# Adding expert groups pairwise on VectorE ahead of TensorE's folding matmuls in a fused RWKV and mixture-of-experts block

## Chip, core and metric

One core of one Trainium2 chip runs the whole program in one launch. The metric is device time in microseconds (us) of that core, from repeated runs; one execution was also recorded by the hardware profiler. Engines are named as in the profile: PE is TensorE (PEld its weight loads), DVE is VectorE, ACT is ScalarE, POOL is GpSimd, SP is SyncE, which here only issues DMAs.

## What is computed

The input is 4 sequences of 2048 tokens with 256 channels. The first half is an RWKV block (layer norm, time mixing with the `wkv` recurrence, a spiking unit, channel mixing, another spiking unit). The second half, the one that the change touches, is a mixture of 16 experts on 8 heads of 32 channels:

```python
h = x @ Wm + bm
t = h.reshape(bs * L_ * H, HD)
logits = t @ expert_emb
w = jax.nn.softmax(logits, axis=-1)
topw, topi = jax.lax.top_k(w, K)
hmid = jax.nn.gelu(jnp.einsum('td,edi->tei', t, W1) + b1, approximate=False)
eo = jnp.einsum('tei,eio->teo', hmid, W2) + b2
sel = jnp.take_along_axis(eo, topi[:, :, None], axis=1)
comb = (sel * topw[:, :, None]).sum(axis=1)
out = comb.reshape(bs, L_, d)
return out @ Wo + bo
```

All 16 experts are computed for every token and head; the weight is zero for the 14 that are not chosen. Everything is float32.

## The kernel before

The tokens are cut into 16 chunks of 128 tokens of each of the 4 sequences, 512 columns in all. A chunk n goes through four parts, which are Python generators of one body for each engine: `mix` (RWKV time mixing), `channel` (channel mixing, routing), `experts` with `second` (the two expert layers) and `tail` (the output projection, the last norm, the store). The parts of different chunks overlap: one pass of the main loop does `mix(n)`, `channel(n - 1)`, `experts(n - 2)` with `second(n - 2)`, and `tail(n - 3)`.

Each `yield "label"` names the step that follows it. `run(order, *parts)` walks a hand-written string of labels (`MERGED` for the loop of 13 passes, `FIRST`, `FILL1` and `FILL2` ahead of it, `DRAIN1`, `DRAIN2` and `TAIL` behind it) and lets the part whose next label it is go on. Every engine walks the same string and takes from it the steps that it has. So the string sets the order of each engine's queue, the DMA queue of SP among them; semaphores do the rest. No engine can overtake in its own queue.

The steps that matter here, by label:

- `l0` to `l63` (PE, line 1155): first expert layer, two matmuls for one expert and one pair of heads, into one of two buffers `hp`; `e0` to `e63` (ACT, line 584) apply the gelu and write `g`.
- `y0`, `y0_` to `y15`, `y15_` (PE, line 1177): second layer for a group of 4 experts, four 32-column matmuls side by side into one bank of `rp`; without `_` for the first head of the pair, with `_` for the second. 4 pairs of heads x 4 groups are 16 units.
- `c0`, `c0_` to `c15`, `c15_` (DVE, lines 987 and 991): read a bank of `rp`, add `b2`, multiply by the routing weight `wbs`, write slot `u % 8` of `cw`. There is one `rp`, so `y(u+1)` waits for `c(u)` and `y(u+1)_` for `c(u)_` (line 1169).
- `q0`, `q1` (PE, `combine`, line 1134): after units 7 and 15, `stack` (four 32x32 identities on top of each other) folds the four experts of a group to 32 rows, and PSUM adds up the 4 groups of a pair of heads: 16 matmuls. `cb0`, `cb1` (ACT) copy the result out; `out` (PE, line 1192) is the projection, `z` (DVE, line 998) its bias and statistics.
- `w0` to `w15` (SP, line 352): the routing weights of a unit, read back from `wd` in HBM; `ws` writes `wd`; `sp0`, `sp1` (line 326) spread the tokens over `ts`; `xl` loads `xt`.
- `gt` to `fl2` (DVE): gate, second spiking unit, two normalisations, and a test that branches to a slow path if any unit fires (`if_fires`, line 773; the slow path isn't taken in the profile); `kv` to `kv3` are the PE matmuls ahead of `gt`. `pq`, `nm`, `y` (DVE, lines 829 to 854) are the `wkv` recurrence, with a reciprocal of 128x1024 in `y`. `lg`, `rb`, `rc`, `rd` are the routing; `li`, `fl`, `d2`, `mx2` the first spiking unit and the input of `r2` (PE, line 1057).

Of the kernel before, what the change touches and what calls it, by code (L numbers as in the profile page):

```python
# [47 lines left out]
l62 l63 c13_ e62 e63 w14 y14_ li rd w15 c14 wT c14_ y15 wc ws sp1 y15_ c15 c15_ ft fl d2 mx2""".split()
# [10 lines left out]
w8 re ex2 l35 l36 ft2 pq e35 q0 cb0 l37 nm y8 e36 l38 c8 e37 l39 y8_ e38 l40 e39 c8_ fl2 l41 y9 w9 c9 y9_ xs w10
t4 e40 l42 e41 c9_ l43 yt e42 e43 pj pj_ th y l44 e44 l45 tl0 y10 c10 e45 y10_ l46 e46 l47 l48 e47 w11 tl1 l49  # L60
c10_ e48 e49 l50 lg e50 sp0 l51 y11 e51 c11 y11_ l52 ra rb u e52 y12 c11_ l53 e53 l54 l55 y12_ e54 l56 e55 e56
rc w12 l57 e57 u_ w13 l58 c12 l59 e58 y13 c12_ y13_ c13 e59 l60 c13_ l61 e60 y14 e61 l62 e62 l63 li y14_ e63 w14
rd sm1 c14 wT c14_ w15 wc ws y15 y15_ c15 ft c15_ fl d2 mx2 sp1""".split()
DRAIN1 = """l0 w0 l1 e0 w1 q1 l2 e1 l3 cb1 out e2 e3 l4 e4 l5 r2 l6 z r2_ e5 l7 e6 n5 e7 l8 rr y0 c0 y0_ e8 y1 c0_ y1_ l9 e9
# [1172 lines left out]
```

## Time and profile before

| | us |
|---|---|
| median of 3 runs | 2229.89 (2228.57 to 2231.21) |
| profiled execution, its own time | 2230.55 |
| its span, first to last instruction | 2228.8 |
| PE busy | 2089.2 (94%) |
| DVE busy | 1490.0 (67%) |
| ACT busy | 1478.4 (66%) |
| POOL busy | 209.4 (9%) |

Busy is the time in which an engine has at least one instruction of its own in work. The profiler follows matmuls as they are issued and models their ends, so four matmuls side by side in different columns of the array overlap in the record. An fp32 matmul appears as two records.

### The profile page before, as it was taken

To read this page: it belongs to the slowest core of one execution; us is meant where nothing else is said; L and a number is where in the kernel's file an instruction comes from. 1 tells how busy PE (TensorE), PEld (TensorE's weight loads), DVE (VectorE), ACT (ScalarE), POOL (GpSimd) and SP (SyncE) were. 2 spreads that over 40 slices of the span, in tenths; PEclk is the share of its full clock that TensorE was granted. 3 is DMA by queue.
4 is the path that set the end of the run, shared out by engine and by line. 5 is a ranking of instruction groups with operands and counts; after the bars stand their busy time and mean duration, and the time that the engine had idled before them with its cause. 6 is when DMAs were issued, how large, how long until landed. Compare 5 with 4: busy or idle time off the path is not lost. (4 is left out here: it accounts for less than half of the span.)

```text
span 2228.8 us, 31573 instructions
## 1 busy us (share of the span) xinstructions
PE 2089.2 (94%) x9824; PEld 936.3 (42%) x9824; DVE 1490.0 (67%) x2212; ACT 1478.4 (66%) x1518; POOL 209.4 (9%) x333
## 2 busy tenths in 40 slices
...
GB/s 107 10 38 94 76 125 79 109 111 84 120 75 136 76 110 103 89 127 80 131 83 104 109 76 136 76 115 97 95 118 85 128 85 107 105 89 120 104 153 93
DMA packets 119700, 220.27 MB, mean 99 GB/s; under 512 B 34496, under 2 KB 64064, under 8 KB 119616
## 3 DMA queue, kind: packets, MB, share of 16 engines
...
## 5 line engine op out<-in xcount | busy, mean ns | idle before, releaser
L584 ACT ACTIVATE g<-hp,b1t 128x1024 f32<-128x1024 f32 x1003 | 1066.5, 1113 | 455.9 <-PE hp L1155 416.9
L1155 PE MATMUL hp<-ts,w1s 128*128 128x512 f32 x2006 | 730.5, 473 | 31.2 <-ACT g L584 29.3
L1155 PEld LDWEIGHTS hp<-ts,w1s 128*128 128x128 f32 x2006 | 351.5, 189 | 402.4 <-ACT g L584 197.5
L1177 PE MATMUL rp<-g,w 128*32 128x512 f32 x4096 | 507.4, 600 | 3.8 <-DVE cw L987 2.4
L987 DVE SCALAR_TENSOR_TENSOR cw<-rp,b2t,wbs 128x512 f32<-128x512 f32 x256 | 191.5, 748 | 226.4 <-PE rp L1177 203.5
L1057 PE MATMUL mp<-s,fwk 128*128 128x512 f32 x512 | 246.4, 605 | 5.8 <-ACT c L557 2.3
L1097 PE MATMUL mp<-c,fwv 128*128 128x512 f32 x512 | 231.1, 595 | 1.2 <-ACT c L557 1.2
L991 DVE SCALAR_TENSOR_TENSOR cw<-rp,b2t,wbs 128x512 f32<-128x512 f32 x256 | 191.6, 748 | 35.9 <-PE rp L1177 23.6
L1177 PEld LDWEIGHTS rp<-g,w 128*32 128x32 f32 x4096 | 99.9, 108 | 234.7 <-issue 199.5
L1097 PEld LDWEIGHTS mp<-c,fwv 128*128 128x128 f32 x512 | 95.7, 189 | 112.2 <-issue 108.4
L1057 PEld LDWEIGHTS mp<-s,fwk 128*128 128x128 f32 x512 | 93.4, 190 | 117.0 <-issue 92.0
L1134 PE MATMUL rp<-cw,stack 128*32 128x512 f32 x1024 | 116.5, 595 | 1.0 <-DVE cw L991 1.0
L894 DVE COPY c<-last_v 128x8 f32<-128x8 f32 x16 | 2.8, 177 | 161.6 <-PE mp L1097 153.9
L845 DVE RECIPROCAL s<-s 128x1024 f32<-128x1024 f32 x16 | 104.7, 6544 | 0.0
L1057 PE MATMUL mp<-s,wo 128*128 128x512 f32 x128 | 66.8, 650 | 32.2 <-DVE last_y L854 22.2
L998 DVE TENSOR_TENSOR comb<-rp,bo_b 128x1024 f32<-128x1024 f32 x16 | 19.6, 1225 | 112.7 <-PE rp L1192 112.7
L557 ACT ACTIVATE c<-mp 128x1024 f32<-128x1024 f32 x64 | 65.6, 1025 | 42.7 <-PE mp L1057 42.4
L453 POOL TENSOR_TENSOR tiny_c<-rs,one 128x4 f32<-128x4 f32 x16 | 10.2, 636 | 874.5 <-DVE last_v L916 874.5
L887 DVE TENSOR_TENSOR c<-c 128x1024 f32<-128x1024 f32 x64 | 78.0, 1221 | 21.0 <-ACT c L557 20.4
L428 POOL TENSOR_TENSOR tiny_a<-mv_a,eps 128x4 f32<-128x4 f32 x16 | 3.2, 199 | 877.4 <-DVE mv_a L664 877.4
L1057 PE MATMUL mp<-s,fwr 128*128 128x512 f32 x128 | 62.7, 633 | 9.3 <-DVE s L879 9.3
L1057 PE MATMUL mp<-s,wk 128*128 128x512 f32 x128 | 64.5, 631 | 5.2 <-DVE s L809 3.6
...
## 6 DMA issues: line engine op xcount, KB each, us to landing
wbs<-wd SPq DMA_DIRECT2D x1024, 128.0 KB, 2.6
ts<-c SPq DMA_DIRECT2D x512, 64.0 KB, 2.0
...
```

The lines of the kernel that those rows point to most:

```text
L557: sc.activation(kk[r], mp[:, :, :], ACT.Relu).then_inc(s["relu"], 1)
L584: sc.activation(g[:, i % GS], (hidden3[i % 3] if last else hp[i % 2])[:, :, :], ACT.Gelu, bias=b1t[:, e:e + 1]).then_inc(s["g_ok"], 1)
L845: q.did(ve.reciprocal(DEN, DEN))
L887: ve.tensor_tensor(kk[r], kk[r], kk[r], ALU.mult).then_inc(s["sq"], 1)
L987: ve.scalar_tensor_tensor(cw[:, u % CW, 0], rp[:, 0, :], b2t[:, gg:gg + 1], wbs[:, i, 0], ALU.add, ALU.mult).then_inc(s["c_ok0"], 1)
L991: ve.scalar_tensor_tensor(cw[:, u % CW, 1], rp[:, 1, :], b2t[:, gg:gg + 1], wbs[:, i, 1], ALU.add, ALU.mult).then_inc(s["c_ok"], 1)
L998: ve.tensor_tensor(z, otok, bo_b[:, :].rearrange("p (o c) -> p o c", o=1).to_broadcast([P, B, C]), ALU.add).then_inc(s["fin"], 1)
L1057: t = te.matmul(mp[:, m, :], w[:, k, c:c + P], rhs[:, k, :], start=k == 0, stop=k == nk - 1)
L1097: t = te.matmul(mp[:, h, :], fwv[:, k, h * P:(h + 1) * P], kk[r][:, k % 2, :], start=k == 0, stop=k == FB - 1)
L1134: t = te.matmul(rp[HD * r:HD * r + HD, c, :], stack[:, :], cw[:, (r // 2) * NG + gg, r % 2, :], start=gg == 0, stop=gg == NG - 1)
L1155: t = te.matmul(into[:, h, :], w1s[:, e, :], ts[:, 2 * q + h, :], start=True, stop=True)
L1177: t = te.matmul(rp[HD * j:HD * j + HD, i, :], w2[:, EG * gg + j, :], g[:, (EG * u + j) % GS, i, :], start=True, stop=True)
```

## The change

Behind every second unit VectorE adds the slot of the unit to the slot of the unit before, in place (`a1`, `a3`, ... `a15`, each a 128x1024 fp32 add), after waiting for its own two writes. `combine` reads only the four even slots of its eight and waits for the fourth add of its half (`pair_ok`) instead of `c_ok0`. PE so issues 8 fold matmuls where it issued 16.

```diff
+    PAIRS = UNITS // 2
...
                     ve.scalar_tensor_tensor(cw[:, u % CW, 1], rp[:, 1, :], b2t[:, gg:gg + 1], wbs[:, i, 1],
                                             ALU.add, ALU.mult).then_inc(s["c_ok"], 1)
+                    if u % 2:
+                        yield f"a{u}"
+                        dve.wait_ge(s["c_ok0"], m * UNITS + u + 1)
+                        dve.wait_ge(s["c_ok"], m * UNITS + u + 1)
+                        ve.tensor_tensor(cw[:, u % CW - 1], cw[:, u % CW - 1], cw[:, u % CW], ALU.add).then_inc(s["pair_ok"], 1)
...
             def combine(m, c):
 
-                pe.wait_ge(s["c_ok0"], m * UNITS + CW * c + CW)
                 pe.wait_ge(s["c_ok"], m * UNITS + CW * c + CW)
-                for gg in range(NG):
+                pe.wait_ge(s["pair_ok"], m * PAIRS + CW // 2 * (c + 1))
+                for gg in range(0, NG, 2):
                     for r in range(4):
                         t = te.matmul(rp[HD * r:HD * r + HD, c, :], stack[:, :], cw[:, (r // 2) * NG + gg, r % 2, :],
-                                      start=gg == 0, stop=gg == NG - 1)
+                                      start=gg == 0, stop=gg == NG - 2)
```

In `FILL2`, `DRAIN1` and `DRAIN2` the adds are put in and nothing else moves. `MERGED` is a new string. Its start and the piece from `ft2` to `lg`, before and in the change (the steps of all engines):

```diff
-MERGED = """l0 l1 e0 q1 l2 e1 cb1 e2 l3 w0 r2 e3 r2_ rr l4 l5 out e4 e5 f0 l6 z e6 l7 f0_ l8 e7 xl y0 y0_ st0 g0 f1 e8 c0 l9
+MERGED = """xl w0 l0 e0 l1 q1 l2 e1 cb1 l3 out r2 e2 e3 l4 z e4 st0 l5 r2_ l6 rr y0 e5 y0_ c0 f0 l7 e6 xb c0_ e7 n5 f0_ w1
...
-e35 ap3 ap4 y7_ ex w8 c7 c7_ ft2 fl2 r r_ re q0 l36 ex2 l37 cb0 y8 pq y8_ e36 l38 c8 e37 l39 t4 e38 l40 e39 y9
-c8_ y9_ e40 yt l41 l42 nm pj e41 l43 w9 e42 l44 e43 c9 e44 l45 c9_ w10 y10 l46 w11 y10_ y e45 e46 l47 l48 e47
-e48 l49 e49 c10 pj_ th xs l50 sm1 l51 y11 c10_ tl0 e50 c11 y11_ e51 c11_ tl1 lg l52 w12 l53 y12 e52 e53 ra rb
+e33 l35 ap4 ve ft2 c7 e34 fl2 y7_ r st c7_ e35 xs r_ ex a7 re q0 ex2 w9 pq l36 l37 cb0 y8 y8_ e36 c8 e37 c8_ l38
+e38 l39 l40 nm e39 l41 e40 e41 y9 w10 c9 y9_ l42 c9_ e42 y t4 l43 a9 w11 yt e43 l44 l45 e44 l46 y10 e45 y10_ c10
+l47 e46 e47 l48 e48 pj l49 e49 pj_ c10_ th l50 l51 tl0 y11 tl1 y11_ e50 c11 c11_ lg a11 e51 l52 l53 w12 y12 e52
```

VectorE's queue in a pass of the loop, around the reciprocal (`c9`, `c9_`, then `y`, then `c10`). Before:

```order
L987 SCALAR_TENSOR_TENSOR cw<-rp,b2t,wbs 128x512
L991 SCALAR_TENSOR_TENSOR cw<-rp,b2t,wbs 128x512
L845 RECIPROCAL s<-s 128x1024
L847 SCALAR_TENSOR_TENSOR s<-s 128x1024
L849 TENSOR_TENSOR s<-s 128x8x128
L850 COPY s<-last_y 128x8
L852 SCALAR_TENSOR_TENSOR s<-half,s 128x1032
L854 COPY last_y<-s 128x8
L987 SCALAR_TENSOR_TENSOR cw<-rp,b2t,wbs 128x512
L991 SCALAR_TENSOR_TENSOR cw<-rp,b2t,wbs 128x512
```

The same place in the change:

```order
L990 SCALAR_TENSOR_TENSOR cw<-rp,b2t,wbs 128x512
L994 SCALAR_TENSOR_TENSOR cw<-rp,b2t,wbs 128x512
L848 RECIPROCAL s<-s 128x1024
L850 SCALAR_TENSOR_TENSOR s<-s 128x1024
L852 TENSOR_TENSOR s<-s 128x8x128
L853 COPY s<-last_y 128x8
L855 SCALAR_TENSOR_TENSOR s<-half,s 128x1032
L857 COPY last_y<-s 128x8
L1000 TENSOR_TENSOR cw<-cw 128x1024
L990 SCALAR_TENSOR_TENSOR cw<-rp,b2t,wbs 128x512
```

The add `a9` (line 1000) stands behind `y` and ahead of `c10`; nothing that stood between `gt` and `c10` has left that stretch.

VectorE's queue at the end of a pass (`c13`, `c13_` to `c15_`), before:

```order
L987 SCALAR_TENSOR_TENSOR cw<-rp,b2t,wbs 128x512
L991 SCALAR_TENSOR_TENSOR cw<-rp,b2t,wbs 128x512
L860 TENSOR_SCALAR s,mx<-mp 128x8x128
L966 TENSOR_TENSOR c<-c 128x512
L967 TENSOR_TENSOR c<-c,rsm 128x512
L972 TENSOR_TENSOR c<-c 128x16x2x16
L987 SCALAR_TENSOR_TENSOR cw<-rp,b2t,wbs 128x512
L991 SCALAR_TENSOR_TENSOR cw<-rp,b2t,wbs 128x512
L987 SCALAR_TENSOR_TENSOR cw<-rp,b2t,wbs 128x512
L991 SCALAR_TENSOR_TENSOR cw<-rp,b2t,wbs 128x512
L774 TENSOR_REDUCE fm<-mp 1x1
```

In the change:

```order
L990 SCALAR_TENSOR_TENSOR cw<-rp,b2t,wbs 128x512
L994 SCALAR_TENSOR_TENSOR cw<-rp,b2t,wbs 128x512
L969 TENSOR_TENSOR c<-c 128x512
L970 TENSOR_TENSOR c<-c,rsm 128x512
L975 TENSOR_TENSOR c<-c 128x16x2x16
L1000 TENSOR_TENSOR cw<-cw 128x1024
L990 SCALAR_TENSOR_TENSOR cw<-rp,b2t,wbs 128x512
L994 SCALAR_TENSOR_TENSOR cw<-rp,b2t,wbs 128x512
L863 TENSOR_SCALAR s,mx<-mp 128x8x128
L990 SCALAR_TENSOR_TENSOR cw<-rp,b2t,wbs 128x512
L994 SCALAR_TENSOR_TENSOR cw<-rp,b2t,wbs 128x512
L1000 TENSOR_TENSOR cw<-cw 128x1024
```

Two adds have come in, the second as the last step ahead of `q1`, and `li` (line 860, now 863) has moved between `c14_` and `c15`.

TensorE's queue at the start of a pass, in the change (`l1`, `q1`, `l2`, `l3`, `out`, `r2`); before, `out` stood behind `r2`, `r2_`, `l4` and `l5`, and `q1` had 16 matmuls:

```order
L1163 MATMUL hp<-ts,w1s 128x512 x2
L1138 ISA
L1139 ISA
L1142 MATMUL rp<-cw,stack 32x512 x8
L1159 REGISTER_ALU
L1163 MATMUL hp<-ts,w1s 128x512 x2
L1159 REGISTER_ALU
L1163 MATMUL hp<-ts,w1s 128x512 x2
L1197 ISA
L1200 MATMUL rp<-fo,comb 128x256 x8
L1087 ISA
L1045 ISA
```

`q1` has halved, and the projection `out` now follows it after only two steps of the first layer. The step `wT` (line 1125), the transpose behind which SP writes `wd` and then issues `sp1`, has moved from ahead of `y15` to behind `y15_`, and `xl` from behind `w0` to ahead of it.

## Rows read from the trace of the kernel before

**Rows 1.** The page, busy time: engine, us (share of the span) x instructions

```profile
PE 2089.2 (94%) x9824; PEld 936.3 (42%) x9824; DVE 1490.0 (67%) x2212; ACT 1478.4 (66%) x1518; POOL 209.4 (9%) x333
```

**Rows 2.** Windows, one pass of the loop; the first row names the columns

```profile
core 0: us, PE busy (x) PEld busy (x) DVE busy (x) ACT busy (x) POOL busy (x), PEclk, DMA share, GB/s
1183.00:1314.00 131.00, 128.93 (x615) 58.05 (x615) 92.21 (x138) 92.71 (x95) 13.23 (x19) 1.00 0.36 102
```

**Rows 3.** Windows: `gt` to `y11`, `y11` to `q1`, `q1` to the next `gt`

```profile
1297.20:1335.30 38.10, 36.11 (x189) 15.04 (x187) 36.38 (x41) 30.90 (x32) 9.05 (x9) 1.00 0.27 83
1335.30:1359.60 24.30, 24.30 (x139) 9.92 (x139) 20.85 (x33) 19.80 (x21) 0.00 (x0) 1.00 0.51 143
1359.60:1428.20 68.60, 68.56 (x293) 33.08 (x293) 35.11 (x65) 42.00 (x44) 4.21 (x9) 1.00 0.34 99
```

**Rows 4.** Timeline of DVE, `gt` to `c10`: start, us, operation [idle before <-releaser]

```profile
1297.21 0.18 DVE L894 COPY c<-last_v 128x8 f32<-128x8 f32 x1 [10.75 <-PE mp L1097]
...
1305.97 0.75 DVE L987 SCALAR_TENSOR_TENSOR cw<-rp,b2t,wbs 128x512 f32<-128x512 f32 x1
1306.83 0.75 DVE L991 SCALAR_TENSOR_TENSOR cw<-rp,b2t,wbs 128x512 f32<-128x512 f32 x1
...
1318.94 1.23 DVE L841 SCALAR_TENSOR_TENSOR s<-s,QS 128x1024 f32<-128x1024 f32 x1
1320.08 1.22 DVE L842 TENSOR_TENSOR s<-s,PS 128x1024 f32<-128x1024 f32 x1
1321.48 0.75 DVE L987 SCALAR_TENSOR_TENSOR cw<-rp,b2t,wbs 128x512 f32<-128x512 f32 x1 [0.18 <-DVE s L842]
...
1322.94 6.54 DVE L845 RECIPROCAL s<-s 128x1024 f32<-128x1024 f32 x1
...
1334.48 0.75 DVE L987 SCALAR_TENSOR_TENSOR cw<-rp,b2t,wbs 128x512 f32<-128x512 f32 x1
```

**Rows 5.** Timeline of PE, `y11` of the same pass

```profile
1335.29 1.92 PE L1177 MATMUL rp<-g,w 128*32 128x512 f32 x16
```

**Rows 6.** Timeline of DVE in the next pass: end of `fl2`, then `c10`

```profile
1442.76 0.15 DVE L655 COPY tick<-tick 128x1 f32<-128x1 f32 x1 [3.56 <-issue]
...
1467.76 0.75 DVE L987 SCALAR_TENSOR_TENSOR cw<-rp,b2t,wbs 128x512 f32<-128x512 f32 x1
```

**Rows 7.** Timeline of PE in the next pass: `y11`

```profile
1468.56 1.92 PE L1177 MATMUL rp<-g,w 128*32 128x512 f32 x16 [2.22 <-DVE cw L987]
```

**Rows 8.** The page, group of adds on DVE of the size of the new ones

```profile
L887 DVE TENSOR_TENSOR c<-c 128x1024 f32<-128x1024 f32 x64 | 78.0, 1221 | 21.0 <-ACT c L557 20.4
```

**Rows 9.** Timeline of DVE, `y11` to `q1`: three idle times

```profile
1343.95 0.69 DVE L950 SCALAR_TENSOR_TENSOR c<-c 128x512 f32<-128x512 f32 x1 [1.18 <-ACT c L572]
...
1351.43 0.75 DVE L991 SCALAR_TENSOR_TENSOR cw<-rp,b2t,wbs 128x512 f32<-128x512 f32 x1 [0.21 <-PE rp L1177]
...
1357.74 0.75 DVE L987 SCALAR_TENSOR_TENSOR cw<-rp,b2t,wbs 128x512 f32<-128x512 f32 x1 [0.87 <-PE rp L1177]
```

**Rows 10.** Timeline of PE: `q1`, then `l2` and `l3`

```profile
1359.59 3.64 PE L1134 MATMUL rp<-cw,stack 128*32 128x512 f32 x32
1363.16 1.20 PE L1155 MATMUL hp<-ts,w1s 128*128 128x512 f32 x4
```

**Rows 11.** Timeline of SP's queue: `sp1` and `xl`

```profile
1226.92 10.11 SPq L326 DMA_DIRECT2D ts<-c  x16
...
1239.83 0.40 SPq L316 DMA_DIRECT2D xt<-in_L_attn_x  x1
```

**Rows 12.** Timeline of DVE behind them: `st0` and `c0`

```profile
1245.60 1.41 DVE L660 BATCH_NORM_STATS2 stats_a<-xt 128x6 f32<-128x256 f32 x4 [1.18 <-issue]
...
1247.51 0.75 DVE L987 SCALAR_TENSOR_TENSOR cw<-rp,b2t,wbs 128x512 f32<-128x512 f32 x1
```

**Rows 13.** Windows: a part of `DRAIN2`

```profile
2137.00:2179.00 42.00, 41.97 (x251) 18.74 (x247) 16.57 (x30) 36.95 (x36) 1.21 (x2) 1.00 0.55 163
```

**Rows 14.** Timeline of PE, the last `q1`

```profile
2211.04 3.64 PE L1134 MATMUL rp<-cw,stack 128*32 128x512 f32 x32 [0.97 <-DVE cw L991]
```

More of the change, by code:

```diff
@@ L48 @@
[L48 removed]
+MERGED = """xl w0 l0 e0 l1 q1 l2 e1 cb1 l3 out r2 e2 e3 l4 z e4 st0 l5 r2_ l6 rr y0 e5 y0_ c0 f0 l7 e6 xb c0_ e7 n5 f0_ w1
+l8 g0 sm0 l9 y1 y1_ e8 e9 w2 c1 f1 l10 l11 f1_ e10 e11 g1 c1_ l12 l13 y2 f2 e12 l14 e13 l15 f2_ w3 e14 e15 ap0
+s0 l16 g2 y2_ a1 t1 e16 l17 c2 at c2_ l18 ct y3 w4 y3_ e17 e18 d1 f3 l19 mxk e19 c3 s1 c3_ f3_ w5 mxv g3 l20 l21
+e20 y4 y4_ k l22 e21 a3 fz e22 c4 l23 e23 mxr k_ l24 ke s2 c4_ o e24 y5 y5_ kv c5 s3 l25 l26 e25 c5_ kv1 l27 e26
@@ L49 @@
+a13 u_ e60 l61 l62 w14 e61 y14 e62 sm1 l63 e63 y14_ c14 y15 w15 c14_ li y15_ c15 c15_ a15 wT wc ft fl d2 mx2 ws
+sp1""".split()
 FIRST = """xl st0 sm0 ap0 t1 at ct d1 mxk mxv mxr pb0 k k_ ke v v_ ve o dl pb1 ex r r_ re ex2 pq nm y pb2 u u_ li ft sm1 fl
@@ L59 @@
[L59 to L63, printed above, removed]
@@ L69 @@
-ap4 y8 l39 e39 y8_ l40 c8 e40 w9 l41 e41 y9 fl2 c8_ l42 t4 l43 c9 e42 l44 y9_ e43 y10 l45 yt c9_ e44 l46 w10
-y10_ e45 xs l47 e46 e47 l48 pj w11 pj_ c10 e48 th c10_ l49 tl0 tl1 l50 e49 e50 lg l51 y11 y11_ c11 w12 e51 ra
-l52 y12 e52 c11_ y12_ sp0 w13 rb l53 e53 c12 c12_ w14 l54 rc e54 l55 e55 l56 l57 e56 y13 l58 e57 e58 c13 l59 e59
-y13_ l60 e60 l61 y14 c13_ e61 l62 l63 rd wT y14_ c14 e62 c14_ e63 wc w15 y15 ws c15 sp1 y15_ c15_""".split()
-DRAIN2 = """w0 l0 e0 l1 l2 q1 e1 l3 e2 cb1 l4 e3 out e4 w1 l5 e5 l6 xb z l7 y0 y0_ e6 c0 l8 l9 e7 e8 e9 l10 e10 c0_ w2 y1 c1
```

50 lines of the change are left out of this document (29 added, 21 removed).

## The prediction

> **What bounds the kernel now.** I read the page first: PE is busy 94% of the span, DVE 67%, ACT 66% [rows 1]. Then the time by passes of the loop: a pass takes 131.0 us, and PE is busy 128.93 of them at full granted clock (1.00, the 2.4 GHz level), DVE 92.21 [rows 2]. So PE looks like the bound, and the shares look like 30% of spare DVE. The windows by stretch say something else. From `gt` to `y11` DVE is busy 36.38 of 38.10 us, from `y11` to `q1` 20.85 of 24.30, and in the rest 35.11 of 68.60 [rows 3]. The spare time of DVE lies almost all in the third stretch, between `q1` and the next `gt`.
>
> How tight the first stretch is stands in the timelines. `gt` starts at 1297.21, when PE's `kv3` is done, DVE then works without a gap of more than some tenths until `c10` at 1334.48, which ends at 1335.23 [rows 4]; PE starts `y11`, which needs that bank of `rp`, at 1335.29, 0.06 later and with no idle time of its own before it [rows 5]. DVE and PE arrive there together. What happens when DVE is late can be read in the next pass, by chance: the test in `fl2` has an idle time of 3.56 us in DVE there [rows 6] (about 1.0 in the other passes), `c10` starts at 1467.76, 133.28 us after the one before instead of 131.0, and PE idles 2.22 us in front of `y11` [rows 6, 7]. A delay of 2.3 us on DVE in this stretch became 2.2 us of the pass; no later slack took it back. This is the row on which I build: the loop has a cycle that goes over DVE from `gt` to `c10`, then over PE from `y11` through `q1` to `kv3`, and both halves are full.
>
> **The change, part by part.** I cut the pass at the same three places.
>
> *Price of an add.* The same operation with the same shape takes 1.22 us [rows 8]. Since it waits for the write just before it, I take 1.25 start to start; 1.14 is what such an operation costs when the next needn't wait (1318.94 to 1320.08), 1.40 the longest gap between starts there (1320.08 to 1321.48) [rows 4]. Those are the ends.
>
> *`gt` to `y11`, DVE's half.* The orders show `a7` and `a9` inside it and nothing taken out: +2.50. PE arrives earlier at `q0` and `y9`, so small waits go: `c7_` starts 0.86 behind `c7` and not 0.67 (DVE's usual gap for this shape; a 0.75 us operation overlaps the next by some 0.08), and `c9` 1.40 behind its predecessor and not 1.25, with some 0.12 more behind it; together 0.46 [rows 4]. `fl2` now sits between `c7` and `c7_` and may wait 0.1 for `ft2`. Sum +2.1. PE has in the same stretch one `l` step more and 1.7 us less of `q0`; it ends early and waits for `c10`. So the halved `q0` is worth nothing: it lies in the stretch that DVE sets. Ends: +1.8 (adds at 1.14) and +2.5.
>
> *`y11` to `q1`.* PE has 24.30 us of work here and no idle time [rows 3], and the order leaves that work as it is (12 `l` steps, `y11` to `y15_`, `lg`, `u`, `wT`, `ft`, `l0`, `l1`). DVE had 24.12 from the end of `c10` to the end of `c15_`. It gets `a11`, `a13` and `a15`. `a11` falls into the wait of 1.18 for ACT's exponential. The waits of 0.21 and 0.87 [rows 9] go, because `li` now covers `y15`, and some 0.5 with them in second halves that start late. 24.1 - 2.3 - 0.5 + 3 x 1.25 = 25.1: `q1`, which waits for `a15`, comes about 0.8 later than PE could start it. Ends: 0 (PE's own 24.3 hold) and +1.3.
>
> *`q1` to the next `gt`, PE's half.* `q1` takes 3.57 us start to start, for 16 fold matmuls, four side by side [rows 10]; half of the streaming goes, 1.72. One `l` step has moved over `kv3` into the next stretch, 0.5 (two take at most 1.20 [rows 10]). That is -2.2. Against it stand two moves. `out` ahead of `r2` costs nothing: `cb1` takes 0.6 us on ACT and `l2`, `l3` cover it, and `z` comes earlier. But `wT` now follows `y15_`, so SP's `ws` and the 16 DMAs of `sp1` (10.1 us [rows 11]) start some 2.5 us later against it, and `xl` stands behind them. Before, `xl` is issued 11.2 us after the start of `q1` (1239.83 against 1359.59 - 131.0). Now: 2.5 later, 2.1 earlier because it has passed `w0`, and `q1` itself comes 1.1 later behind `wT` and `ft`; that makes 10.5. DVE's `st0` comes 5.8 after the issue, with 1.18 of idle time in which it waits for `xt`; `c0` starts 1.9 later and takes 0.75 [rows 12]: done at 18.9, or some 18.5 since `xt` now lands without four DMAs of `w0` ahead of it. PE reaches `y1`, which needs `c0`, at 18.0 (`q1` 1.85, eight `l` steps 3.9, `out` 3.45, `r2`, `r2_`, `f0` and `f0_` 6.9, `y0` and `y0_` 1.9). I take +0.5; ends 0 and +1.5. Sum -1.7.
>
> *A pass:* +2.1 + 0.8 - 1.7 = +1.2; I take +1.1, since the 0.8 by which `q1` is late also gives `xt` time. Over 13 passes +14.3.
>
> *Outside the loop* the old order holds and the adds are put in. In `FILL2` I expect the same two halves as in the loop (`a7`, `a9`, and `a15` ahead of the first `q1`, against one `q0` that DVE hides): +2. `DRAIN1` has no `mix`, DVE has room, and two folds go: -3.0. In a part of `DRAIN2` PE is busy 41.97 of 42.00 us and DVE 16.57 [rows 13]: two folds, less some 0.5 where an add holds the next `c`: -2.9. The last `q1` waits for DVE already [rows 14]: +1.25 for `a15` and -1.7 for the fold, -0.4. Together -4.3; ends -8 (every fold in full, no add felt) and 0.
>
> **Sum:** +14.3 - 4.3 = +10.0 on the profiled execution's 2230.55 us (span 2228.8 and 1.75 around it), so 2240.5. The median of the runs is 0.66 lower; 2229.89 + 10 = 2240.
>
> **Rule against row.** PE has 3.44 us less to do per pass (two folds of 1.72), and the rows say that this counts only where PE isn't waiting for DVE [rows 7, 10]; so the sum takes one fold of the two. The Trainium skill, page "Perfetto Trace Analysis", section "Identifying the Most-Contended Engine", would have one pick the engine with the highest occupancy and improve that one first; by it this change takes work from the right engine, and all of it should come back (rival A). The same page, under "Optimization Strategy", adds that a kernel can have several regimes with different bounds, which is how the windows here look.
>
> **Rivals.**
>
> A. *PE is the bound everywhere and keeps its gain* (faster). 32 folds x 1.72 = 55 us, 2175. For it: 94% busy [rows 1], and a new order could hide the adds. Against it: `a7` and `a9` stand in front of `c10` in a stretch where 2.3 us of delay cost 2.2 us [rows 6, 7]. A middle course, in which only `q1` counts, would be 13 x -1.7 and the ends, some 2204. Together 0.07.
>
> B. *Only the DVE cycle holds, the two waits that I added to it don't* (`q1` starts when PE is there, `xt` is in time). Then a pass is +2.1 - 2.2 = -0.1, with the ends -5.6: 2224. The row for it is the third of [rows 3]: PE has slack nowhere, but DVE has much there. 0.20.
>
> C. *The loads come late* (slower still). If `xt` or the routing weights of `w0` land 2 us later than I count, `c0` and `y1` move with them, one for one, from the point at which `st0`'s idle time passes about 1.7 us; with it PE idles some 4 us per pass in two places. A pass is then +2.6, in all +30: 2260. The clock stayed at 1.00 through the gap of 2.22 [rows 2, 7], so I add nothing for it. 0.13.
>
> D. *My forecast*, 2228 to 2250: 0.60.
>
> **How the numbers follow.** The predicted time is D's, 2240. Its own range is from the ends above: a pass between +0.3 and +1.8. One thing more moves all cases: long waits in the branch of `if_fires` like the one in [rows 6], 2.3 us each, of which the program before has about two; its code moves, and there may be none or four, 5 us either way. From 2221 to 2257 only A, the lower edge of B and half of C are left out, 0.07 + 0.04 + 0.08. About 0.2% (4.5 us) is what a measurement of this kernel can tell from no change, so faster means below 2225.4 and slower above 2234.4. B falls half on either side of 2225: 0.10 faster, 0.10 same. D has 0.07 below 2234. Faster 0.17, same 0.17, slower 0.66.
>
> **What would show it.** The passes: 132.1 us (131.5 to 133) between reciprocals. PE's busy share falls, in the windows from about 98% of a pass to about 95%, with idle time in front of `y11` released by DVE's `cw` of some 2 us in every pass, and smaller ones before `q1` (released by the add) and `y1`. DVE is busy about 102 us per pass, with hardly any idle time from `gt` to `a15`. Wrong would be: no idle time on PE before `y11` (then the stretch had slack that I don't see); adds of much less or more than 1.22; a pass below 130 us.

## The result: slower by 51 us, and the profile after

| | before | after |
|---|---|---|
| median on the same chip, 4 runs each | 2229.93 us | 2280.93 us (2279.06 to 2289.05) |
| span of the profiled execution | 2228.8 us | 2287.3 us |

The ratio is 1.0237, 95% interval 1.0225 to 1.0249. I had forecast 2240 us and a range of 2221 to 2257: the sign is right, the size is five times what I gave. The profiled execution of the changed kernel is its slowest, 8 us over the median; its mean granted clock is 0.975 of full speed, that of the three others 0.978 to 0.980.

The page of the changed kernel, busy times as in [rows 1]:

```profile
PE 2068.0 (90%) x9312; PEld 922.3 (40%) x9312; DVE 1631.4 (71%) x2340; ACT 1476.4 (65%) x1518; POOL 145.2 (6%) x333
L1000 DVE TENSOR_TENSOR cw<-cw 128x1024 f32<-128x1024 f32 x128 | 156.6, 1224 | 7.0
```

The 128 adds take 1224 ns each, as the price said. PE has lost 512 records and only 21 us of busy time, and the span has grown by 58.5.

The windows of two passes of the changed kernel, cut as in [rows 3]: `gt` to `y11` (A below), `y11` to `q1` (B), `q1` to the next `gt` (C), then a piece of the second B. Columns as in [rows 2]:

```profile
1465.92:1506.30 40.38, 35.68 (x173) 14.71 (x171) 38.59 (x43) 33.46 (x35) 4.04 (x9) 1.00 0.30 91
1506.30:1533.31 27.01, 24.31 (x137) 10.13 (x137) 24.33 (x37) 18.01 (x19) 0.00 (x0) 1.00 0.44 126
1533.31:1600.22 66.91, 66.72 (x275) 31.98 (x275) 37.98 (x67) 41.02 (x43) 4.22 (x9) 1.00 0.34 94
1600.22:1640.60 40.38, 35.67 (x173) 14.72 (x171) 38.60 (x43) 33.47 (x35) 4.04 (x9) 1.00 0.29 91
1640.60:1669.16 28.56, 25.88 (x137) 10.39 (x137) 24.42 (x37) 18.13 (x19) 0.00 (x0) 0.94 0.43 119
1669.16:1736.06 66.90, 66.71 (x275) 31.99 (x275) 37.99 (x67) 41.01 (x43) 4.21 (x9) 1.00 0.34 94
1651.00:1657.00 6.00, 5.09 (x22) 1.46 (x22) 5.37 (x9) 4.10 (x5) 0.00 (x0) 0.72 0.44 109
```

A was forecast at 40.2 and is 40.38, C at 66.9 and is 66.91. B was forecast at 25.1; it is 27.0 in five passes and about 28.5 in eight, and in the eight the granted clock is below 1.00: for some microseconds behind 1651 it is at the lower level (1.2 GHz). The 2.7 us are one thing, the 1.5 us of half clock another.

PE in B of the second pass; columns: start, us, operation, [idle before <-releaser]:

```profile
1640.61 1.92 PE L1185 MATMUL rp<-g,w 128*32 128x512 f32 x16 [1.66 <-DVE cw L990]
...
1651.64 0.73 PE L1163 MATMUL hp<-ts,w1s 128*128 128x512 f32 x2 [1.16 <-ACT g L587]
1652.65 0.98 PE L1163 MATMUL hp<-ts,w1s 128*128 128x512 f32 x2 [0.27 <-ACT g L587]
...
1664.29 1.92 PE L1185 MATMUL rp<-g,w 128*32 128x512 f32 x16 [0.28 <-ACT g L587]
...
1667.48 0.27 PE L1083 MATMUL mp<-ident,mx 128*1 128x128 f32 x1 [0.68 <-ACT c L578]
1668.04 1.20 PE L1163 MATMUL hp<-ts,w1s 128*128 128x512 f32 x4 [0.29 <-issue]
1669.17 1.06 PE L1142 MATMUL rp<-cw,stack 128*32 128x512 f32 x8
```

The idle time ahead of `y11` was forecast (some 2 us, released by DVE); it lies in A. The five behind it were not: 1.16 + 0.27 + 0.28 + 0.68 + 0.29 = 2.68 us, all that B is longer without the half clock. ACT releases four of them and no engine the last. `q1`, for which I had added a wait, has none. ACT at the same time:

```profile
1647.23 1.28 ACT L575 ACT_TABLE_LOAD   x1
1648.53 0.63 ACT L575 ACTIVATE c<-c 128x512 f32<-128x512 f32 x1
1649.18 1.28 ACT L587 ACT_TABLE_LOAD   x1
1650.47 3.13 ACT L587 ACTIVATE g<-hp,b1t 128x1024 f32<-128x1024 f32 x3
```

For the exponential of the routing (`ra`) ACT loads another table and then the gelu's again, 1.28 us each. For 3.2 us no `g` is made, both buffers `hp` are full and PE stands. The kernel before has the same two loads; there `u_` stood behind `y12_` and gave PE some 1.7 us of other work in the meantime. Its row in the kernel before (the next one starts 1.43 us later):

```profile
1344.89 1.99 PE L1057 MATMUL mp<-s,wo 128*128 128x512 f32 x4
```

In the new order `u_` stands behind `l60`. The Trainium skill, "ScalarE: Activation LUTs", section "What ACT_TABLE_LOAD costs", gives some 1283 ns for a load and with a drain 2.66 us for a switch of tables. The trace agrees on the load (1.28 us) and not on the drain: each operation starts within 0.03 us of the end of the one before, and the two switches with the exponential between them take 3.24 us.

**Where the 58.5 us of the profiled execution lie**, from the starts of `gt`, `y11` and `q1` summed over the 13 passes: A +27.7, B +47.1 (of which 13 x 2.7 = 35.1 without the half clock, the other 12 by it), C -24.1, ahead of the first of these passes +6.0, behind the last +1.9. A and C each count one long wait of the kernel before (2.3 and 2.2 us, the branch of [rows 6]) that the changed kernel did not have.

### The profile page after: what moved, and what is told of

It reads as the page before. It is cut to its first block and busy times, and to the rows that moved or that the text cites. A ratio compares the mean times of both kernels' runs of the same rounds, so it can differ in the third digit from the quotient of the medians.

```text
span 2287.3 us, 30792 instructions
## 1 busy us (share of the span) xinstructions
PE 2068.0 (90%) x9312; PEld 922.3 (40%) x9312; DVE 1631.4 (71%) x2340; ACT 1476.4 (65%) x1518; POOL 145.2 (6%) x333
## 5 line engine op out<-in xcount | busy, mean ns | idle before, releaser
L1163 PE MATMUL hp<-ts,w1s 128*128 128x512 f32 x2006 | 742.3, 478 | 66.0 <-ACT g L587 59.5
L1185 PE MATMUL rp<-g,w 128*32 128x512 f32 x4096 | 520.8, 611 | 29.0 <-DVE cw L990 20.9
L1000 DVE TENSOR_TENSOR cw<-cw 128x1024 f32<-128x1024 f32 x128 | 156.6, 1224 | 7.0
L560 ACT ACTIVATE c<-mp 128x1024 f32<-128x1024 f32 x64 | 65.6, 1025 | 39.6 <-PE mp L1065 36.6
L663 DVE BATCH_NORM_STATS2 stats_a<-xt 128x6 f32<-128x256 f32 x64 | 22.6, 414 | 67.9 <-issue 67.1
L812 DVE SCALAR_TENSOR_TENSOR s<-s,vecs,AT 128x512 f32<-128x512 f32 x96 | 67.2, 745 | 0.5
```

The source lines that it names most:

```text
L560: sc.activation(kk[r], mp[:, :, :], ACT.Relu).then_inc(s["relu"], 1)
L812: q.did(ve.scalar_tensor_tensor(blk(dst, k), blk(D, k), vec(m, k), before(blk(AT, k)), ALU.mult, ALU.add))
L1000: ve.tensor_tensor(cw[:, u % CW - 1], cw[:, u % CW - 1], cw[:, u % CW], ALU.add).then_inc(s["pair_ok"], 1)
L1163: t = te.matmul(into[:, h, :], w1s[:, e, :], ts[:, 2 * q + h, :], start=True, stop=True)
L1185: t = te.matmul(rp[HD * j:HD * j + HD, i, :], w2[:, EG * gg + j, :], g[:, (EG * u + j) % GS, i, :], start=True, stop=True)
```

## The experiments

The stretches are us in an ordinary pass of the 13, with the number where the clock fell in brackets; "falls" counts the passes in which half clock made a stretch longer (in B where nothing else is said). Ratios are to runs of the kernel before on the same chip.

| kernel | A | B | C | falls | median us | ratio, 95% interval |
|---|---|---|---|---|---|---|
| before | 38.1 | 24.3 | 68.6 | 0 | 2229.9 | |
| after | 40.4 | 27.0 (28.5) | 66.9 | 8 | 2280.9 | 1.0225 to 1.0249 |
| e1_order_only | 39.6 (41.3) | 27.0 | 68.7 | 7, in A | 2295.6 | 1.0286 to 1.0321 |
| e2_adds_old_order | 40.5 | 26.3 (27.8) | 68.8 | 9 | 2300.8 | 1.0304 to 1.0339 |
| e3_old_tail | 40.4 | 26.05 | 66.9 | 0 | 2257.8 | 1.0114 to 1.0147 |
| e4_a9_later | 39.25 (40.25) | 27.6 (29.1) | 66.9 | 3, and 2 in A | 2271.6 | 1.0185 to 1.0222 |
| e5_hybrid_no_adds | 39.6 (41.2) | 24.3 | 68.7 | 4, in A | 2253.3 | 1.0091 to 1.0124 |
| e6_pool_hybrid | 40.3 (40.6, 43.75) | 25.1 | 68.0 | 3, in A | 2267.8 | 1.0157 to 1.0191 |
| e7_pool_old | 38.5 | 25.1 | 69.4 | 0 | 2261.7 | 1.0130 to 1.0164 |
| e8_u_late | 40.4 | 27.6 (29.1) | 66.9 | 5 | 2287.4 | 1.0241 to 1.0276 |
| e9_u_back | 40.4 | 27.6 | 66.9 | 0 | 2278.2 | 1.0206 to 1.0237 |
| e10_q1_pairs | 38.1 | 27.1 (28.5) | 67.5 | 1 | 2255.6 | 1.0104 to 1.0135 |
| e11_one_pair | 38.1 | 24.9 | 68.6 | 1 | 2237.8 | 1.0022 to 1.0049 |
| e12_q0_pairs | 39.1 | 24.3 | 68.6 | 0 | 2240.4 | 1.0036 to 1.0064 |
| e13_tail_first_old | 40.4 | 26.85 | 66.9 | 0 | 2270.3 | 1.0164 to 1.0198 |
| e14_tail_second_old | 40.4 | (29.24) | 66.9 | 13 | 2295.3 | 1.0255 to 1.0313 |
| e15_before_u_late | 38.1 | 25.7 (27.2) | 68.7 | 6 | 2254.4 | 1.0091 to 1.0125 |

### The order and the adds apart

**e1_order_only.** The edit to the kernel before, one line of `MERGED` shown:

```diff
-e28 kv2 e29 l30 kv3 l31 e30 l32 c5_ y6 y6_ e31 e32 st gt
+kv2 dl l28 e27 e28 l29 e29 kv3 gt l30 w6 l31 y6 e30 y6_
```

> The kernel before with the loop order of the changed kernel and no adds: every combine has its 16 matmuls, the stages outside the loop are those of before. Theory 1 (the 51 us are the adds ahead of y11, the place of ScalarE's table loads and of wT in the new order, and half clock behind the gaps): A stays at 38.1 us, B gets the gap of some 1.8 us ahead of l57 and some 0.5 us at wT and ft, so it is 26 to 27 us, C loses 0.5 us; a pass is about 132.5 us and the kernel 2250 us (2243 to 2262, the upper end if the clock also falls). Theory 2 (the order is innocent, the adds take all of it): 2230 us. Theory 3 (the order alone takes all of it, the adds nothing): 2273 us or more.

2295.6 us: the order alone costs more than the whole change, so the time is that of theory 3 and not the 2250 of theory 1. B is 27.0, the upper edge of theory 1 for it, with DVE busy 20.73 us of it, so no add is needed for the long B:

```profile
1604.65:1644.28 39.63, 37.11 (x189) 15.12 (x187) 36.57 (x41) 31.75 (x33) 3.45 (x9) 1.00 0.29 93
1644.28:1671.28 27.00, 24.31 (x139) 10.14 (x138) 20.73 (x34) 19.76 (x21) 0.00 (x0) 1.00 0.43 126
1671.28:1740.00 68.72, 68.52 (x291) 32.62 (x291) 34.51 (x63) 41.05 (x43) 4.22 (x9) 1.00 0.33 92
1331.27:1372.54 41.27, 38.76 (x190) 15.30 (x188) 37.27 (x42) 31.86 (x33) 3.48 (x9) 0.96 0.28 90
```

A, which I had put at 38.1, is 39.63, and 41.27 where the clock fell (last row). PE has an idle time of its own there, behind a copy that ACT now makes ahead of the gelu:

```profile
1770.16 0.74 PE L1155 MATMUL hp<-ts,w1s 128*128 128x512 f32 x2 [1.18 <-ACT g L584]
```

```profile
1767.08 1.12 ACT L584 ACTIVATE g<-hp,b1t 128x1024 f32<-128x1024 f32 x1 [1.32 <-PE hp L1155]
1768.09 1.00 ACT L560 COPY c<-mp 128x1024 f32<-128x1024 f32 x1
1768.98 4.14 ACT L584 ACTIVATE g<-hp,b1t 128x1024 f32<-128x1024 f32 x4
```

In the changed kernel this idle time of A is there as well, and DVE's 40.4 us cover it.

**e2_adds_old_order.** The edit to the changed kernel, a piece of `MERGED`:

```diff
-y6 e30 y6_ v e31 w7 l32 l33 xf li2 v_ c6 e32 l34 c6_ y7
+l32 c5_ a5 y6 y6_ e31 e32 st gt w7 v l33 li2 e33 c6
```

> The changed kernel with the loop order of before, each add right behind the second group of its pair. Theory 1: A +2.1 to +2.5, B +0.8 to +1.0, C -1.7, so a pass of some 132.3 us, 13 x 1.3 = 17 us, and 7.8 us outside the loop: 2255 us, up to 2268 if the clock falls to half behind the gap ahead of y11 in most passes, as it does in the changed kernel. Theory 2 (adds take all): 2281 us. Theory 3 (order takes all): 2230 to 2238 us.

2300.8 us, worse than every theory had it, and in part for a reason of its own. C does not fall at all (68.8), though `q1` is half as long. PE in e2 behind `q1`:

```profile
1270.34 1.92 PE L1141 MATMUL rp<-cw,stack 128*32 128x512 f32 x16 [1.07 <-DVE cw L999]
1272.20 1.20 PE L1162 MATMUL hp<-ts,w1s 128*128 128x512 f32 x4
1274.96 1.55 PE L1064 MATMUL mp<-s,fwr 128*128 128x512 f32 x3 [1.57 <-DVE s L881]
```

`r2` waits for `mx2`, which DVE can only do behind `a15`; the long `q1` had covered that. In the new order `out` stands ahead of `r2` and covers it, and the saving is real. So the order and the adds cost 67 and 73 us alone and 51 together, each over the kernel before on its own chip: adding the adds to the new order gains some 16 us.

**e3_old_tail.** The edit, from `lg` on:

```diff
-l54 y12_ ra e54 l55 e55 l56 e56 rb l57 c12 c12_ y13 e57 rc l58
-c14_ li y15_ c15 c15_ a15 wT wc ft fl
+e53 ra rb l54 e54 c12 u l55 e55 y12_ u_ l56 e56 l57 e57 c12_ y13
+y14_ li rd a13 w15 c14 wT c14_ y15 wc ws sp1 y15_ c15 c15_ a15 ft fl
```

> The changed kernel, but from lg on the loop order is that of before: u_ is back between y12_ and l56, wT ahead of y15, the adds a13 and a15 behind rd and c15_. Theory 1: A 40.4 and C 66.9 as in the changed kernel, B 25.3 to 26 in place of 27.0 or 28.5, with no gap for the table load ahead of l57 and half clock in few passes or none: a pass of 132.6 to 133.3 us, the kernel 2259 to 2269 us. Theory 2 (the adds alone take it): 2278 to 2281 us. If the clock falls for the gap ahead of y11 alone, B keeps 1.5 us in some passes and the kernel is near 2275 us.

2257.8 us, B 26.05 in every pass, close to theory 1 (at most 26, and 2259 us). With the same adds and the same front half this kernel is 30 us over the kernel before and not 51: the tail was worth some 21 us. The windows and, behind them, PE at the end of B:

```profile
1446.53:1486.92 40.39, 37.35 (x174) 14.93 (x172) 38.60 (x43) 31.79 (x33) 4.04 (x9) 0.96 0.30 91
1486.92:1512.97 26.05, 24.38 (x138) 9.89 (x137) 24.00 (x35) 20.83 (x22) 0.00 (x0) 1.00 0.51 141
```

```profile
1508.85 1.92 PE L1184 MATMUL rp<-g,w 128*32 128x512 f32 x16 [0.61 <-DVE cw L989]
...
1512.97 1.49 PE L1141 MATMUL rp<-cw,stack 128*32 128x512 f32 x12 [1.07 <-DVE cw L999]
```

This is the kind of wait that I had forecast at `q1`: here it stands ahead of `y15` too, and B is 1.75 us longer where I had 0.8. The clock falls here too, in A of five passes (0.96), and A is no longer for it: PE waits for DVE there anyway.

**e5_hybrid_no_adds.** e3's order without the adds, in the kernel before.

```diff
-l62 c13_ e62 e63 w14 y14_ li rd a13 w15 c14 wT c14_ y15
+l62 c13_ e62 e63 w14 y14_ li rd w15 c14 wT c14_ y15
```

> The kernel before (no adds, 16 matmuls in each combine, the stages outside the loop as before) with the loop order of e3_old_tail: the changed kernel's order up to lg, the order of before from there on. Theory (the new order has two faulty places, one in A and one in its tail): A 39.6 us as in e1_order_only, with the gap of 1.36 us ahead of a hidden product of TensorE in A and half clock there in some passes (then 41.2), B back at 24.3 to 24.8 us, C 68.7: a pass of 132.7 to 134.3 us, the kernel 2250 to 2270 us. Rival (the long B comes from the front half, whose work arrives late in B): B stays 27.0 us and the kernel is at 2290 us.

As the theory had it to the tenth: 39.6, 24.3, 68.7. So the new front half costs 1.5 us in A (and half clock in four passes), the new tail 2.7 in B, and the two don't touch each other.

### Inside the tail

**e8_u_late.** e3 with one step moved.

```diff
-l55 e55 y12_ u_ l56 e56 l57 e57 c12_ y13 sm1 l58 e58 l59 w13 y13_ rc e59 l60
+l55 e55 y12_ l56 e56 l57 e57 c12_ y13 sm1 l58 e58 l59 w13 y13_ rc e59 l60 u_
```

> The kernel of e3_old_tail with one step moved: u_ from between y12_ and l56 to behind l60, where the changed kernel has it. Theory (TensorE has nothing left to do while ScalarE loads its two tables): the gap of 1.3 us ahead of a product of B is back, B is 27.0 us in place of 26.05 and 28.5 us in the passes in which the clock falls: the kernel is 12 us slower than e3_old_tail without falls (2270 us), up to 2282 us with falls in two passes of three. Rival (it was wT behind y15_ that cost the time): B stays 26.05 us, the clock falls only in A, the time 2258 us.

B 27.6, and 29.1 in five passes. The theory held against its rival, with the cost too low: I had said 27.0 and 28.5 and at most 2282 us, and the kernel takes 2287.4.

**e9_u_back.** The changed kernel with `u_` alone put back.

```diff
-w12 y12 e52 u e53 l54 y12_ ra e54 l55
+w12 y12 e52 u e53 l54 y12_ u_ ra e54 l55
```

> The changed kernel with one step moved back: u_ between y12_ and l56, where it stood before. Theory (the displaced u_ alone opens the gap for the table loads in B): A 40.4 and C 66.9 us as they were, B 27.0 - 1.5 = 25.5 us with the gap ahead of l57 gone and no half clock in B: a pass of 132.8 us and the kernel 2253 us, at most 2262. Rival (the rest of the new tail, wT behind y15_ and li ahead of rd, costs as much): B 26.5 us or more, the kernel over 2268 us.

The theory fell: B is 27.6, not 25.5. Only the half clock in B is gone, and with 8 passes of it the time should be near 2270; it is 2278, since an ordinary B is 0.6 longer. The waits of 1.16 and 0.27 us behind the table loads are gone, and PE waits for `g` at other `l` steps instead (0.73, 0.74 and 0.27 us in an ordinary pass). So in the changed kernel the place of `u_` is not the whole cause: ACT is late for PE in this tail with `u_` in either place.

**e13_tail_first_old, e14_tail_second_old.** The tail cut in two at `y13`; e13 gives back its first part, e14 the second.

```diff
-lg a11 e51 l52 l53 w12 y12 e52 u e53 l54 y12_ ra e54 l55 e55 l56 e56 rb l57 c12 c12_ y13
+lg a11 e51 l52 w12 l53 y12 e52 e53 ra rb l54 e54 c12 u l55 e55 y12_ u_ l56 e56 l57 e57 c12_ y13
```

```diff
-e57 rc l58 w13 c13 y13_ e58 c13_ sp0 rd l59 e59 l60 a13 u_
+e57 u_ sm1 l58 e58 l59 w13 y13_ rc e59 l60 e60 l61 sp0 c13
...
-c14_ li y15_ c15 c15_ a15 wT wc ft fl
+y14_ li rd a13 w15 c14 wT c14_ y15 wc ws sp1 y15_ c15 c15_ a15 ft fl
```

> The changed kernel with the part of the tail from lg to y13 in the order of before (u_ in it), and the new order from there on. Theory 1 (the loss is in the part with ScalarE's table loads, where four hidden products follow each other without TensorE work between them): B 26.05 to 26.5 us, the kernel 2258 to 2264 us, no half clock in B. Theory 2 (the loss is behind y13, where wT, wc and ft now follow y15): B 27 us or more, the kernel 2270 us or more.

> The complement: the changed kernel with its own order up to y13, then u_, then the order of before. Theory 1: B 27 us or more, with half clock in some passes, the kernel 2270 to 2285 us. Theory 2: B 26.1 us, the kernel 2258 us.

B of e13 and of e14:

```profile
1626.95:1653.82 26.87, 24.61 (x137) 10.06 (x137) 24.32 (x37) 19.61 (x21) 0.00 (x0) 1.00 0.45 127
```

```profile
1511.80:1541.04 29.24, 26.05 (x137) 10.31 (x138) 24.00 (x35) 19.04 (x20) 0.00 (x0) 0.94 0.45 125
```

Over e3's 26.05, the new order of the second part alone (e13) costs 0.8 and no half clock in B. That of the first part alone (e14) costs 3.2 in all 13 passes. Of this 1.44 us are the waits behind the table loads (1.15 and 0.29), and the other 1.75 is left for the clock, which fell in B of each pass. Neither theory is right alone: both parts hold a loss, the one with the table loads the larger. The two don't simply add up, and PE's idle times say why. With the second part as before, PE waits for DVE ahead of `y15_` and `q1` (0.59 and 1.07 in e14, as in e3). With the new one these two are gone, and ACT's 0.28 and 0.68 and the 0.29 behind them stand in their place (e13 has besides 0.73 and 0.27 for `g` at other `l` steps). So the changed kernel is at 24.3 + 1.4 + 1.25 = 27.0, and e14 at 24.3 + 1.4 + 1.7 and the clock.

**e15_before_u_late.** The kernel before, no adds, the same one step.

```diff
-l55 e55 y12_ u_ l56 e56 l57 e57 c12_ y13 l58 e58
+l55 e55 y12_ l56 e56 l57 e57 c12_ y13 l58 e58
...
-l60 e60 l61 sp0 c13
+l60 u_ e60 l61 sp0 c13
```

> The kernel before with no adds and one step moved, u_ from between y12_ and l56 to behind l60. Theory (u_ is what TensorE does during ScalarE's two table loads): B 24.3 + 1.5 = 25.8 us, the gap ahead of a product of B about 1.3 us, the kernel 2249 us; if the clock falls behind it in two passes of three as in e8_u_late's third, up to 2262 us. Rival (the gap hurts only together with the adds): B 24.3 us and the kernel 2229 us.

2254.4 us, as the theory had it: one displaced step of some 1.7 us, nothing else, costs 25 us. B of two of its passes, then PE and ACT in the second:

```profile
1751.29:1776.95 25.66, 23.79 (x139) 10.16 (x138) 20.85 (x33) 19.78 (x21) 0.00 (x0) 1.00 0.49 136
...
1883.69:1910.90 27.21, 25.34 (x138) 10.68 (x137) 20.86 (x33) 19.77 (x21) 0.00 (x0) 0.94 0.45 128
```

```profile
1894.72 0.73 PE L1155 MATMUL hp<-ts,w1s 128*128 128x512 f32 x2 [1.36 <-ACT g L584]
1895.73 0.83 PE L1155 MATMUL hp<-ts,w1s 128*128 128x512 f32 x2 [0.27 <-ACT g L584]
1896.49 1.94 PE L1177 MATMUL rp<-g,w 128*32 128x512 f32 x8
...
1900.06 1.07 PE L1177 MATMUL rp<-g,w 128*32 128x512 f32 x8
```

```profile
1890.32 1.28 ACT L572 ACT_TABLE_LOAD   x1
1891.61 0.63 ACT L572 ACTIVATE c<-c 128x512 f32<-128x512 f32 x1
1892.26 1.28 ACT L584 ACT_TABLE_LOAD   x1
```

1.35 us of idle time per pass, and 1.55 more in six of them by the clock: 8 `y` matmuls take 1.94 us and, 3.6 us later, 1.07 (the last two PE rows).

### What a pair costs and what it gives

**e4_a9_later.** The changed kernel, `a9` from ahead of `c10` to behind `c10_`.

```diff
-l43 a9 w11 yt e43
+l43 w11 yt e43
...
-pj_ c10_ th
+pj_ c10_ a9 th
```

> The changed kernel, with the add a9 moved behind c10_, so that one add less lies on VectorE between gt and c10. Theory 1: A falls by the one add, 1.25 us, to 39.1 us; C as it was; B 27.0 us, or 28.2 if the add only moves into it. With the gap ahead of y11 some 0.6 us in place of 1.85 us, the clock stays up if that gap is what makes it fall: 2262 us; if the gap ahead of l57 makes it fall, 2274 us. A rival: A isn't set by VectorE's chain but by the loads or TensorE's own turns; then A stays 40.4 us and the time 2281 us.

A falls by 1.1 (1.25 forecast), B takes 0.6 of it back, and the kernel gains 8 us. With A's idle time cut, half clock in B is rarer (3 passes), not gone; in two other passes it fell in A and made that 1.0 longer.

**e12_q0_pairs, e10_q1_pairs, e11_one_pair.** The order of before, with the adds of the first half alone, of the second half alone, and of units 8 and 9 alone. The edit to `combine`, with `PAIR` the odd units that get an add:

```diff
-                for gg in range(0, NG, 2):
+                folded = [u % CW for u in PAIR if u // CW == c]
+                for gg in range(NG):
                     for r in range(4):
+                        left = [x for x in range(NG) if (r // 2) * NG + x not in folded]
+                        if gg in left:
...
+    PAIR = [1, 3, 5, 7]
+    PAIR = [9, 11, 13, 15]
+    PAIR = [9]
```

In e10 `a9` stands behind `c11_`, `a11` behind `c12_` and `out` ahead of `r2`; in e11 `a9` stands behind `c13_`.

> The order of before with the four pairs of the first half alone: the first combine, which lies in A, has 8 matmuls, the second 16. Theory (A is set by VectorE from gt to c10, so a shorter combine there buys nothing, and a7 lies on that chain): A 38.1 + 1.2 = 39.3 us, B 24.3, C 68.6: 2245 us. Rival (TensorE sets A as well): A falls by up to 1.8 us and the kernel to 2206 us or so.

> The order of before, with the four pairs of the second half added on VectorE and the first half's combine left at 16 matmuls; a9 stands in B behind c11_, and out ahead of r2, so that the shorter combine is followed by work that is ready. Theory (a pair costs VectorE's chain more in B than it saves TensorE in C, and pairs of the first half buy nothing): A 38.1, B 24.3 + 2.3 = 26.6, C 68.6 - 1.8 = 66.8 us, a pass of 131.5 us; with less outside the loop too, 2238 us (2232 to 2246). Rival (a pair's add hides in VectorE's waits in B): B under 25.5 us and the kernel at 2222 us, faster than before.

> The order of before with a single pair, units 8 and 9, added on VectorE behind c13_; the second combine has 14 matmuls. Theory: the add lies in B and lengthens it by 0.4 to 1.2 us, C is shorter by 0.46 us at most: 2229 to 2239 us. Rival (the add hides completely): -0.46 us a pass, 2223 us.

e12: C and B stay, A gets 1.05 (`a7`). The halved `q0` gives nothing, and `a1`, `a3`, `a5` cost nothing either, since they lie in C. e10: B +2.8, C -1.1, a pass +1.7 where I had +0.5, and 2255.6 us where I had 2246 at most. e11 is inside its forecast (2229 to 2239), by another sum: it has B at +0.6 and nothing back in C, and the reason is in the row of its `q1`, which is as long as with 16 folds [rows 10]:

```profile
1366.15 3.64 PE L1148 MATMUL rp<-cw,stack 128*32 128x512 f32 x28
```

Four folds run side by side, for four groups of rows; a pair takes one fold each from two of the groups, and the other two set the time. I had missed that in its expectation.

**e6_pool_hybrid, e7_pool_old.** The adds on POOL, none for units 14 and 15; e6 in e3's order, e7 in the order of before with `out` ahead of `r2`.

```diff
+            def pairs(m):
+                for u in range(1, UNITS - 2, 2):
+                    yield f"a{u}"
+                    pool.wait_ge(s["c_ok0"], m * UNITS + u + 1)
+                    pool.wait_ge(s["c_ok"], m * UNITS + u + 1)
+                    pl.tensor_tensor(cw[:, u % CW - 1], cw[:, u % CW - 1], cw[:, u % CW], ALU.add).then_inc(s["pair_ok"], 1)
...
-                for gg in range(0, NG, 2):
-                    for r in range(4):
+                for gg in [0, 2] + [3] * c:
+                    for r in range(2 * (gg == 3), 4):
```

> The loop order of e3_old_tail with the adds on GpSimd in place of VectorE and none for the last pair of a chunk, so that the first combine has 8 matmuls and the second 10. VectorE has its work of before. Theory (what costs is only the adds' place on VectorE's chain): A 39.6 us (41.2 where the clock falls), B 24.3 to 24.8 us, C 68.7 - 1.4 = 67.3 us: 131.5 us a pass, the kernel 2235 us, up to 2255 with falls. Rival (GpSimd's adds slow VectorE's operations beside them, or come too late for the combine): single VectorE operations in A and B take longer than before and the kernel is over 2260 us.

> The loop order of before with the adds on GpSimd (none for the last pair), and one step moved: out stands ahead of r2. Theory: A 38.1, B 24.3, C 67.3 to 68.6 us, depending on whether r2 waits for mix2 as in e2_adds_old_order: a pass of 129.7 to 131.0 us and the kernel 2212 to 2230 us, the best of all so far. Rival (contention of GpSimd and VectorE, or late adds): A and B longer than before by over 1 us, the kernel 2245 us or more.

By the time both rivals held, 2267.8 and 2261.7 us, but A and B of e7 are only 0.4 and 0.8 us longer, where its rival had over 1. (The pass of 43.75 in e6 has PE waiting 3.55 us for POOL's add ahead of `q0` as well.) The page of e6, then two groups of DVE in the kernel before and the same two in e6:

```profile
PE 2070.1 (91%) x9376; PEld 915.8 (40%) x9376; DVE 1626.5 (72%) x2212; ACT 1475.6 (65%) x1518; POOL 417.7 (18%) x445
L485 POOL TENSOR_TENSOR cw<-cw 128x1024 f32<-128x1024 f32 x112 | 280.9, 2508 | 1375.9 <-DVE cw L999 1375.9
```

```profile
L822 DVE SCALAR_TENSOR_TENSOR s<-O,wneg,s 128x512 f32<-128x512 f32 x32 | 22.5, 746 | 0.0
L669 DVE TENSOR_SCALAR s<-xt,mv_a,rs 128x256 f32<-128x256 f32 x64 | 22.0, 408 | 7.5 <-POOL rs L442 7.5
```

```profile
L830 DVE SCALAR_TENSOR_TENSOR s<-O,wneg,s 128x512 f32<-128x512 f32 x32 | 51.9, 1664 | 0.0
L677 DVE TENSOR_SCALAR s<-xt,mv_a,rs 128x256 f32<-128x256 f32 x64 | 50.9, 857 | 7.5 <-POOL rs L443 7.5
```

With the same 2212 instructions DVE is busy 136.5 us longer, nearly as much as in the changed kernel, which has the adds on it (141.4). And POOL's small operations for the norm now queue behind an add. POOL in e7, then DVE:

```profile
1401.06 2.37 POOL L485 TENSOR_TENSOR cw<-cw 128x1024 f32<-128x1024 f32 x1 [32.55 <-DVE cw L999]
1403.39 0.20 POOL L429 TENSOR_TENSOR tiny_a<-mv_a,eps 128x4 f32<-128x4 f32 x1
...
1406.69 0.20 POOL L443 TENSOR_TENSOR rs<-tiny_a 128x4 f32<-128x4 f32 x1
```

```profile
1406.93 1.38 DVE L677 TENSOR_SCALAR s<-xt,mv_a,rs 128x256 f32<-128x256 f32 x4 [6.01 <-POOL rs L443]
```

`s<-xt` (four records in that row) starts 32.7 us behind `q1` and stood idle 6.01 for it; C is 69.4 where the shorter `q1` promised 67.3. That these waits are all of the difference is not shown.

## Why the prediction was wrong, step by step

- **The cycle.** A is set by DVE and C by PE, with no slack to take a delay back: right. A +2.3 (forecast +2.1), C -1.7 (forecast -1.7); e12 shows that the halved `q0` is worth nothing. But A's margin was narrower than I knew: PE itself needs 39.6 us there in the new order (e1, e5), hidden only because DVE needs 40.4.
- **`y11` to `q1`: this step failed.** I wrote that the order "leaves that work as it is", so that PE's 24.30 us hold and only DVE's adds count, +0.8, at most +1.3. The work is the same (PE is busy 24.31 us of B in the changed kernel), its waits are not; ACT, which feeds PE through two buffers, was left out. In the new order PE waits 1.43 us behind two table loads, 0.28 for another `g`, and 0.68 and 0.29 around ACT's copy ahead of `ft`: 27.0 us with no add at all (e1). The adds alone are worth 1.75 with the tail of before (e3), itself twice my term, and nothing on top of the new one. 13 x 1.9 = 25 us of the miss are this.
- **The clock: this step failed too.** "The clock stayed at 1.00 through the gap of 2.22 so I add nothing" took one idle time as proof for thirteen. Waits of the same kind in other kernels, 2.26 us in e11 and 2.40 in e10, were followed by half clock. In the profiled execution of the changed kernel it cost about 12 us in B and some 3 ahead of the loop.
- **Outside the loop** I had -4.3 and it is +7.8. Ahead of the loop the two halves of a pass cost about 2 as forecast (from the first combine to the `gt` that opens the 13 passes: 119.7 us before, 121.9 in e3, 124.7 in the changed kernel, where the window 284 to 291 has a granted clock of 0.52), half clock some 3 more, and the first combine itself is 1 late. The latter isn't the change: the first combine starts between 255.0 and 259.1 us in these profiles, whatever the order of the loop. Of the drains I had counted folds on an engine that is busy 41.97 of 42.00 us [rows 13] and left out that each combine now starts behind an add. PE waits 1.16, 0.70, 0.70 and 2.30 us for it ahead of the four folds, and only behind the last fold is the time shorter by its 1.7 us; behind the first two it is 1.9 and 0.8 longer, and the cause of that stays open. The last one, behind `a15`:

```profile
2271.27 1.92 PE L1142 MATMUL rp<-cw,stack 128*32 128x512 f32 x16 [2.30 <-DVE cw L1000]
```

and for `c15_` 0.97 before [rows 14].

- **The rivals.** A, PE's gain in full, did not come: the time moved 51 us the other way. The rule put beside it (the Trainium skill, "Perfetto Trace Analysis", section "Identifying the Most-Contended Engine") judges TensorE's headroom by the share of weight loads and the arithmetic done, not by its busy time: weight loads took 42% here [rows 1], so what fell is my reading of the 94% and not that page. B needed `q1` on time; it is, in the changed kernel, yet B is long for another reason. C put the idle time at the loads; `y1` waits for nothing.
- **The sum.** My terms again, with what they measured in the profiled execution: A 27.3 became 27.7, B 10.4 became 47.1, C -22.1 became -24.1, outside -4.3 became +7.8 (I had taken off 1.3 more for an overlap of B and C). That A and C come so near is in part luck: without the long waits of the kernel before, A is 29.9 and C -21.9. The median is 51 and not 58: the other executions have spans of 2277 to 2280 us and a higher mean granted clock (0.978 to 0.980 against 0.975), so less half clock; in which passes is not shown.

What stays open: what decides in which pass the clock falls, and why ACT is late in the tail even with `u_` put back (e9). No version here beats the kernel before; by e11 and e12 a pair costs DVE 0.6 us in B and 1.05 in A, and a halved `q1` gives back 1.72 for four of them, 0.43 each, if no row group is left out.
